# Summing attention contexts by an accumulating DMA instead of by VectorE

### What does this kernel compute?

```python
scores = jnp.einsum('bhnd,bhjcd->bhnjc', q, kc) / jnp.sqrt(jnp.asarray(Dh, dtype=q.dtype))
scores = jnp.clip(scores, -10.0, 10.0)
mask = adj_matrix.reshape(N, Nc, CHUNK)[None, None]
scores = jnp.where(mask == 0, jnp.asarray(-10.0, scores.dtype), scores)
attn = jax.nn.softmax(scores, axis=-1)      # over the 256 keys of one chunk
ctx = jnp.einsum('bhnjc,bhjcd->bhnd', attn, vc)      # sums over the 8 chunks
ctx = ctx.transpose(0, 2, 1, 3).reshape(B, N, Dout)
out = ctx @ Wo.T + bo
out = out + x
```

### What does the change do?

In 25 of the 28 steps behind a group's first chunk, ScalarE writes the scaled contexts of the four heads to one of two new SBUF buffers (128 x 1024 f32, 512 KB over the partitions) in place of the PSUM bank. Once a step's four heads are there, GpSimd issues one DMA that adds the buffer to the group's sum, each waiting for the one before; its place in GpSimd's order is behind the fourth unit of the next step. The context matmuls of those units wait for ScalarE's scaling alone. The last three chunks of the last group (12 units) are added by VectorE as before, the first of them behind the last transfer. The transposes of the first three groups wait for the transfers. The scratch for software-issued DMA is set to 8192 bytes.

```diff
+LAST_BY_DMA = 4
+ADDED_FROM = (STEPS - NC + LAST_BY_DMA + 1) * H
+SUM_LAG = H + 3
...
+def by_dma(s):
+
+    g, c = divmod(s, NC)
+    return 1 <= c and (g < NG - 1 or c <= LAST_BY_DMA)
+
+
+def sums_until(s):
+
+    return sum(by_dma(i) for i in range(s + 1))
...
 def adds_until(k):
 
-    g, c, h = unit(k)
-    return g * (PER_G - H) + ((c - 1) * H + h + 1 if c else 0)
+    return max(k + 1 - ADDED_FROM, 0)
...
+            def sum_scaled(s):
+
+                g = s // NC
+                n = sums_until(s) - 1
+                pool.wait_ge(s_sc, (s + 1) * H)
+                if n:
+                    pool.wait_ge(s_sum, DMA * n)
+                nc.gpsimd.dma_start(ctx0[:, g % 2, :, :], scaled[:, n % 2, :, :],
+                                    accum_op=ALU.add).then_inc(s_sum, DMA)
+
             for k in range(UNITS):
                 g, u = divmod(k, PER_G)
                 if not low_by_vector(k):
                     low0(k)
+                if k % H == SUM_LAG % H and k >= SUM_LAG and by_dma((k - SUM_LAG) // H):
+                    sum_scaled((k - SUM_LAG) // H)
...
-                    pe.wait_ge(s_add, adds_until(PER_G * (g + 1) - 1))
+                    if g < NG - 1:
+                        pe.wait_ge(s_sum, DMA * sums_until(NC * (g + 1) - 1))
+                    else:
+                        pe.wait_ge(s_add, adds_until(UNITS - 1))
...
-                    pe.wait_ge(*((s_add, adds_until(k - 2)) if unit(k - 2)[1] else (s_sc, k - 1)))
+                    pe.wait_ge(*((s_add, adds_until(k - 2)) if k - 2 >= ADDED_FROM else (s_sc, k - 1)))
...
+                n = sums_until(k // H) - 1
+                if by_dma(k // H) and h == 0 and n >= 2:
+                    act.wait_ge(s_sum, DMA * (n - 1))
                 for t in range(GT):
                     o = ps[:, 4 + k % 2, t * DV:t * DV + D]
-                    last = nc.scalar.activation(o if c else ctx0[:, g % 2, t, h * D:h * D + D], o, ACT.Copy,
-                                                scale=rden[:, k % 4, t:t + 1])
+                    if k >= ADDED_FROM:
+                        dst = o
+                    else:
+                        dst = (scaled[:, n % 2] if c else ctx0[:, g % 2])[:, t, h * D:h * D + D]
+                    last = nc.scalar.activation(dst, o, ACT.Copy, scale=rden[:, k % 4, t:t + 1])
...
-                if c >= 2:
+                if k == ADDED_FROM:
+                    dve.wait_ge(s_sum, DMA * sums_until(STEPS - 1))
+                if k - H >= ADDED_FROM:
                     dve.wait_ge(s_add, adds_until(k - H))
...
-                if k >= ADD_LAG and unit(k - ADD_LAG)[1]:
+                if k - ADD_LAG >= ADDED_FROM:
                     add0(k - ADD_LAG)
...
-    nc = _bacc.Bacc("TRN2", target_bir_lowering=False, num_devices=CORES)
+    nc = _bacc.Bacc("TRN2", target_bir_lowering=False, num_devices=CORES, dynamic_dma_scratch_size=8192)
```

More of the change, by code:

```diff
@@ L227, in build @@
         sizes = {"q16": 4096, "k16": 4096, "v_hi": NC * H * DV, "v_lo": NC * H * D, "probs": PROBS * 1024, "low": LOWS * 512,
-                 "parts": 1024, "ctx": 2048}
+                 "parts": 1024, "ctx": 2048, "scaled": 2048}
         sizes1 = {"w_hi": H * NT * DX // 2, "w_lo": H * NT * DX // 2, "steps": 2 * HALF, "g": 2 * HALF, "n": 2 * HALF,
@@ L249, in build @@
         ctx0 = place["ctx"].rearrange("p (s t f) -> p s t f", s=2, t=GT)
+        scaled = place["scaled"].rearrange("p (s t f) -> p s t f", s=2, t=GT)
         a_all = ctx0[:, 1, 0:2, :].rearrange("p t f -> p (t f)").rearrange("p (h s d) -> p h s d", h=H, s=2)
@@ L300, in build @@
         s_add = sem("ctx_added")
+        s_sum = sem("scaled_ctx_summed_by_dma")
         s_fill = sem("side_filled")
```

### What does the profiler show before the change?

One profiled execution on the slowest core, in us unless ns is written; L12 is line 12 of the kernel. 1 busy time (PEld: TensorE's weight loads), 2 busy tenths in 40 slices (PEclk: granted clock), 3 DMA queues, 4 the chain that ended last, 5 costly groups with the idle time before them and its releaser, 6 DMA issues.

```text
span 596.4 us, 21566 instructions; the slowest of 8 cores (585.4 to 596.4 us)
## 1 busy us (share of the span) xinstructions
PE 509.4 (85%) x9180; PEld 419.8 (70%) x9180; DVE 495.0 (83%) x889; ACT 466.6 (78%) x924; POOL 329.6 (55%) x226
## 2 busy tenths in 40 slices
PE   7899799799887899988998886889678869999992
PEld 4577576567555577656776655779677869999992
DVE  2677689888989889899889896656999999999974
ACT  2487678788788997979987987466976767988693
POOL 0466365676998978898969987520543540000102
PEclk9999999999999999999999989989988988999997
DMA  6572834331223331132512003110110151100013
GB/s 194 142 136 67 162 86 129 78 103 37 73 73 76 104 88 57 39 107 73 143 37 71 4 2 73 37 37 3 38 37 4 37 157 24 38 19 23 4 38 107
DMA packets 32192, 41.14 MB, mean 69 GB/s; under 512 B 2592, under 2 KB 20704, under 8 KB 32096
## 3 DMA queue, kind: packets, MB, share of 16 engines
q1 hardware_dynamic: 30816, 39.23, 25.0%
q10 hardware_dynamic: 1280, 0.53, 0.4%
HBM read 29.23 MB, written 4.23 MB: 56 GB/s over the span
## 4 chain that ended last, share of the span: by engine, by line
PE 39%; DVE 23%; ACT 16%; issue 11%; DMA 6%; SPq 2%; POOL 2%; ACTq 0%; DVEq 0%; POOLq 0%
PE ps L854 10%; PE ps L802 8%; PE ps L783 7%; DVE room L1321 7%; PE ps L859 6%; ACT room L945 5%; DVE room L1376 4%; ACT ps L987 4%; DMA room<-room 3%; PE ps L726 3%; ACT room L1045 3%; PE ps L684 2%; DVE room L1346 2%; DMA b_qkv<-bv 2%; DVE edge L1150 2%
## 5 line engine op out<-in xcount | busy, mean ns | idle before, releaser
L543 POOL TENSOR_TENSOR room<-room 128x1024 f16<-128x1024 f32 x112 | 217.8, 1954 | 91.8 <-ACT room L945 86.8
L854 PE MATMUL ps<-room 128*128 128x130 bf16 (+3 forms) x2048 | 170.6, 215 | 22.3 <-DVE room L1376 12.2
L945 ACT ACTIVATE room<-room,consts 128x1024 f32<-128x1024 f32 x128 | 149.4, 1167 | 49.4 <-DVE room L1321 48.0
L802 PEld LDWEIGHTS ps<-room 128*128 128x128 bf16 (+1 forms) x4096 | 138.8, 99 | 60.8 <-issue 42.8
L1321 DVE SCALAR_TENSOR_TENSOR room<-ps,clip_hi 128x1024 f32<-128x1024 f32 x128 | 154.9, 1211 | 21.5 <-PE ps L783 20.6
L802 PE MATMUL ps<-room 128*128 128x65 bf16 (+1 forms) x4096 | 145.8, 195 | 31.2 <-DVE room L1346 26.3
L1045 ACT ACTIVATE room<-adj_in,b_step 128x1024 bf16<-128x1024 f32 (+1 forms) x144 | 141.7, 1045 | 29.9 <-DVE room L1376 27.7
L854 PEld LDWEIGHTS ps<-room 128*128 128x128 bf16 x2048 | 132.6, 100 | 25.4 <-DVE room L1376 12.9
L783 PE MATMUL ps<-room 128*128 128x512 f16 x512 | 132.6, 382 | 10.8 <-DMA room<-room 10.5
L859 PE MATMUL ps<-room,edge 128*128 128x65 bf16 x1376 | 127.2, 196 | 0.0
L1376 DVE TENSOR_TENSOR room<-room,edge 128x1024 bf16<-128x1024 bf16 (+1 forms) x144 | 100.3, 729 | 11.7 <-ACT room L1045 8.0
(11 more groups left out here) (128 smaller groups left out, 510.0 us busy)
## 6 DMA issues: line engine op xcount, KB each, us to landing
adj_in<-adjT SPq DMA_DIRECT2D x32, 512.0 KB, 4.0
room<-room SPq DMA_DIRECT2D x32, 128.0 KB, 2.4
adj_in<-a_scratch SPq DMA_DIRECT2D x8, 512.0 KB, 5.0
xt_wh<-xT SPq DMA_DIRECT2D x4, 512.0 KB, 7.1
xk<-x SPq DMA_DIRECT2D x4, 512.0 KB, 4.6
x_scratch<-xk SPq DMA_DIRECT2D x4, 512.0 KB, 3.5
xt_wh<-x_scratch SPq DMA_DIRECT2D x1, 2048.0 KB, 9.3
room<-room SPq DMA_DIRECT2D x28, 64.0 KB, 2.3
```

What stands on the lines that cost most here:

```text
L543: nc.gpsimd.tensor_tensor(probs_lo[:, k % LOWS, :, :], probs[:, k % PROBS, :, :], probs_hi[:, k % PROBS, :, :], ALU.subtract).then_inc(s_l ...
L802: last = nc.tensor.matmul(ps[:, 4 + k % 2, t * DV:t * DV + width], p[:, slot, j, t * P:t * P + P], v[:, c, h, j, :], start=(j == 0 and t = ...
L854: last = nc.tensor.matmul(o[:, 0:DX if both else DV], g_bufs[:, m % 4, tok], w[:, h, jt, 0:DX if both else DV], start=first, stop=False, s ...
L945: nc.scalar.activation(probs[:, k % PROBS, :, :], probs[:, k % PROBS, :, :], ACT.Exp, scale=0.125, bias=consts[:, 0:1]).then_inc(s_e0, 1)
```

### How long did it take before?

| | |
|---|---|
| measured time, median of 3 | 602.35 us (599.65 to 619.03) |
| span of the profiled execution, slowest core | 596.4 us (all cores 585.4 to 596.4) |
| granted TensorE clock, two dies | 0.977, 0.971 |
| TensorE busy | 509.4 us, 85% |
| VectorE busy | 495.0 us, 83% |
| ScalarE busy | 466.6 us, 78% |
| GpSimd busy | 329.6 us, 55% |
| VectorE additions of contexts (L1346) | 112, 46.6 us |
| GpSimd subtractions (L543) | 112, 217.8 us |

### Did it help?

The edit cost 8.1% of the run time.

The changed kernel takes 651.54 us (median of 4 runs, 649.51 to 656.44), the kernel before 610.69 us in the same comparisons; the ratio is 1.081, 95% interval 1.069 to 1.093. The change makes the kernel 8% slower.

A forecast was written before the change was run, and what follows sets the result against it. No engine in layer 0's attention loop was idle enough to be free, so only a third of VectorE's saving counted: -14 + 3 + 2 + 7 + 2 = 0 against 602.35 us, first group 2 us off, so 600 us; range 587 to 616.

The forecast's parts named there:

- its term for the 25 DMA issues: Layer 0's attention loop: GpSimd issues 25 accumulating transfers, 25 us of its time in all, counted as 2 us lost.
- TensorE stalls about 3.5 us at each of three transposes, 7 us lost in the end: Group ends: the last sum lands near 214 us, TensorE is ready at 210.5; the loop may win back a third.
- An issue takes GpSimd about 1 us: GpSimd in layer 0: an issue priced at half of a 1.95 us subtraction; four in 40 us fill it at 91%.
- ScalarE's scalings into SBUF cost 10 us of its time, 3 us in the end: ScalarE in layer 0: four scalings take 1.02 us into SBUF against 0.93 into PSUM, 100 times 0.1; 3 us counted.
- A third of the 41.6 us is gained, since the other engines are nearly full too: VectorE in layer 0: 100 additions at 416 ns dropped; beside three nearly full engines about 14 us gained.
- a faster first group: Layer 0's first group, where GpSimd is less full: 2 us more off the time.
- The first remaining addition waits about 2 us: VectorE's first remaining addition waits for the last transfer, about 2 us lost.
- The strongest way to the other side: GpSimd issues cost a full 2 us, sums and subtractions come late: about 618 us; slower by over 2% had chance 0.24.

### Why was the prediction wrong?

- The prediction said no change (600 us, range 587 to 616), with a gain from the 100 dropped additions that GpSimd's issues, ScalarE's longer scalings and late sums would eat. Measured are 651.54 us, 8.1% more. The step that failed is its term for the 25 DMA issues: it priced an issue by the time that it takes of GpSimd, 25 us in all, counted 2 us of them as lost, and put the effect of an issue on VectorE at nothing, without a reason. The trace of the kernel before already showed that VectorE's mask operations depend on GpSimd: those of one shape (`clip_hi`) take from 0.40 to 1.69 us. In what follows, the loss of a kernel is how much later VectorE's clip of the last unit of layer 0 starts than in the kernel before, the median over the cores of a profiled execution; the changed kernel's loss is 50.2 us.

- The main cause is that effect. Behind a DMA issue of the changed kernel, GpSimd's operations overlap each other by 0.16 us or more, 0.22 in the median, in place of 0.04 until GpSimd idles next, and a mask operation of VectorE that starts meanwhile can be held until then: up to 8.7 us in place of 1.7. The mean core has 8 to 9 such lockouts, mask operations over 3 us, where the kernel before has none, and they make up 43 us more of VectorE's busy time (`edge` 56.5 us against 32.8, `clip_hi` 33.5 against 14.5), about what the dropped additions had freed (41.6 us). The number that shows it: the old kernel with all its additions, with the same transfers beside it and nothing waiting for them, took 653.43 us (ratio 1.094), as slow as the change; with a pause behind each issue, in which GpSimd clears one column and waits for that, it took 0.9% more than the kernel before, and its loss was 9.1 us in place of 50.3. How an issue makes the later operations overlap stays open. The Trainium skill, "SBUF — State Buffer", section "SBUF: two separate sides", calls the pair of ports that VectorE and GpSimd share an exclusive lock: of a GpSimd operation and a VectorE operation in a two-port mode, whichever starts first has it for the whole instruction, and the other is blocked. The trace of the kernel before agrees: a mask operation of 1.69 us that ended just behind the first boundary between two GpSimd operations. In the changed kernel VectorE gets no turn at five such boundaries, and there the measurement decides.

- "TensorE stalls about 3.5 us at each of three transposes, 7 us lost in the end" had the mechanism right and the size too small. The waits are 18.8 us in all: 3.4, 5.9 and 9.5. The first is as predicted, with the issue 1.2 us ahead of the moment when TensorE is ready. At the other two the issue starts 0.9 and 1.7 us after that moment, and the third transfer lands 7.6 us after its issue began, where 5 us (1 to issue, 4 to land) had been counted. With the pause behind each issue the waits are 21.3 us, and they are the second cause: when the transposes are also freed from the late sum (they wait for the transfer before the last), the loss falls from 35.8 to 16.0 us. With the transposes alone freed it fell only by 5 us (646.80 us, ratio 1.086, no gain by the ratio), since a held mask operation stood at the same place.

- "An issue takes GpSimd about 1 us" was right: 924 ns, 23.1 us in all. That this fills GpSimd and costs the gain there was not: with the pause, GpSimd does still more, and units 20 to 23 of the last three groups, the fullest stretch, were 1.2 to 1.8 us faster than in the kernel before. In the first group they were 1.7 us slower.

- "ScalarE's scalings into SBUF cost 10 us of its time, 3 us in the end": they took 121.4 us of the mean core's ScalarE against 116.4, so 5 us of its time. What that cost in the end no run shows.

- "A third of the 41.6 us is gained, since the other engines are nearly full too" was about right where neither cause acts: over units 8 to 19 of each of the last three groups the kernel with the pause is 2.0 us faster than the kernel before, in 12 units that dropped 5.0 us of additions. But such stretches are short, and the 14 us counted for the whole did not come. Nor did the 2 us for a faster first group: the changed kernel loses 6.2 us in it.

- "The first remaining addition waits about 2 us" measured 3.8 us, and 7.6 us once the lockouts were gone.

- The traffic had no term. Single packets of the accumulating transfers took 0.36 us for 4096 bytes, those of 2048 bytes on the other queue 0.12 us, and TensorE's waits for stacked queries and keys grew from 7.9 to 16.1 us. With the transfers cut to 4 bytes per partition, and all issues kept, the loss was 33.9 us in place of 50.2.

- The strongest way to the other side named in the prediction, 618 us by issues of 2 us that make GpSimd's subtractions and the sums late, happened only in part. The sums were late; the subtractions were not, since TensorE's context matmuls waited 2.1 us for them against 3.8 in the kernel before. It was VectorE that was late, which this way did not have.

### What carries over to other kernels?

Before moving work to a DMA that GpSimd issues, look at what VectorE runs against GpSimd: if it has operations that only get in between two of GpSimd's (in the profile, durations that vary from 0.4 to 1.7 us for one shape), an issue ahead of a long run of GpSimd's work can hold them until that run ends. A clear of one column with a wait for it behind the issue took GpSimd 0.4 us (median; at most 0.9) and ended this; an issue from another queue avoids it where the transfer needs no addition (with plain copies from ScalarE's queue, the kernel took 612.33 us and no mask operation took over 2.5 us). And where two stalls end at the same moment, removing either shows little: take both away before calling one of them harmless.

### What did the runs show of the hardware that was not expected?

- An issue of a DMA on GpSimd changes how the operations behind it run: subtractions of one shape that take 1.88 to 1.90 us where VectorE does not hold them take 2.01 us or more (median 2.16) behind an issue, with the next operation still starting 1.85 us after them, until GpSimd idles or waits for its own result.
- It does not depend on the size: 4 bytes per partition do as 4096 do (longest mask operation 8704 and 8702 ns).
- TensorE's clock fell behind long waits. From the timeline of the changed kernel, four score matmuls behind a wait of 6.5 us take nearly twice what they take 5 us later. The granted clock from 72 to 74 us was 0.50, so 1.2 GHz in place of 2.4:

```profile
72.36 1.89 PE L813 MATMUL ps<-room 128*128 128x512 f16 x4 [6.54 <-DMA room<-room]
...
77.14 1.03 PE L813 MATMUL ps<-room 128*128 128x512 f16 x4
```

The mean granted clock of the dies fell from 0.977 and 0.971 to 0.929 and 0.926. The 50.2 us by which the last unit of layer 0 comes later contain this.
